# Expert lookup: other places for the similarity products, two of the weight applications and some small operations

**Trace summary.** The page is one execution under the profiler, slowest core; times in us unless marked ns, Lnnn a source line. Parts: engine busy times, 40 slices in busy tenths (PEclk is TensorE's granted clock), DMA queues, the critical chain, the costliest instruction groups (busy, mean ns, idle before and its releaser), DMA issues. The chain is left out here.

```text
span 4297.2 us, 100170 instructions
## 1 busy us (share of the span) xinstructions
PE 3735.4 (87%) x36411; PEld 2453.6 (57%) x36411; DVE 3355.6 (78%) x10999; ACT 2056.9 (48%) x2322; POOL 102.7 (2%) x142
## 2 busy tenths in 40 slices
PE   5899627999989999999899994888888888888888
PEld 3688524333333333333333353777777887777778
DVE  4122354888878887888788867999999999999995
ACT  2011122477777776777677742333333333333332
POOL 0200210000000000000000000000000000000000
PEclk8799868799999999999999997899888999998989
DMA  2478634101010101010101030000000000000000
GB/s 107 188 291 297 213 136 110 42 2 18 2 19 2 18 2 19 2 18 2 19 2 18 2 109 26 7 16 15 12 12 12 12 12 12 12 12 12 13 15 11
DMA packets 95395, 198.49 MB, mean 46 GB/s; under 512 B 16192, under 2 KB 75880, under 8 KB 81768
## 3 DMA queue, kind: packets, MB, share of 16 engines
q1 hardware_dynamic: 84448, 168.40, 12.7%
q0 software_dynamic: 4608, 12.59, 0.9%
q10 hardware_dynamic: 6048, 13.63, 0.9%
HBM read 154.74 MB, written 39.85 MB: 45 GB/s over the span
## 5 line engine op out<-in xcount | busy, mean ns | idle before, releaser
L1083 DVE TENSOR_REDUCE mxc<-sq 128x1 f32<-128x512 f32 (+2 forms) x2402 | 1457.3, 641 | 314.5 <-PE sq L1139 169.8
L1006 ACT ACTIVATE pT<-st,abias_pair 128x1024 f32<-128x1024 f32 (+1 forms) x1159 | 1228.5, 1067 | 396.5 <-PE st L1157 249.8
L1139 PE MATMUL sq<-ka,qa 54*128 54x512 f16 (+2 forms) x2402 | 862.5, 377 | 47.4 <-DMA qa<-in_qspec 25.2
L1157 PE MATMUL st<-qa,ka 54*128 54x512 f16 (+1 forms) x2318 | 797.3, 375 | 55.3 <-issue 24.1
L1184 PE MATMUL o<-pT,vpair 128*32 128x256 f32 x8728 | 703.5, 394 | 2.2
L1157 PEld LDWEIGHTS st<-qa,ka 54*128 54x128 f16 x2318 | 203.3, 93 | 625.5 <-issue 479.9
L1615 PE MATMUL ps_up<-arena,G 128*128 128x256 f32 x2048 | 474.1, 394 | 25.1 <-DVE G L1792 25.1
L1574 PE MATMUL ps_down<-xh_t,arena 128*128 128x128 f32 x4096 | 472.8, 276 | 5.4 <-ACT G L1641 5.4
L1574 PEld LDWEIGHTS ps_down<-xh_t,arena 128*128 128x128 f32 x4096 | 466.8, 193 | 12.8 <-ACT G L1641 11.1
L1615 PEld LDWEIGHTS ps_up<-arena,G 128*128 128x128 f32 x2048 | 403.4, 198 | 86.4 <-DVE G L1792 28.5
L1666 ACT ACT_TABLE_LOAD x32 | 41.1, 1283 | 637.0 <-PE ps_up L1615 637.0
(11 more groups left out here) (251 smaller groups left out, 4384.8 us busy)
## 6 DMA issues: line engine op xcount, KB each, us to landing
w<-in_w SPq DMA_DIRECT2D x80, 1024.0 KB
kq<-halves SPq DMA_DIRECT2D x8, 1024.0 KB, 3.9
ka<-kq SPq DMA_DIRECT2D x54, 128.0 KB
qa<-kq SPq DMA_DIRECT2D x54, 128.0 KB
sorted_x<-blank SPq DMA_DIRECT2D x5, 1024.0 KB, 9.0
xs<-sorted_x SPq DMA_DIRECT2D x40, 128.0 KB
sorted_y<-y ACTq DMA_DIRECT2D x40, 128.0 KB, 1.7
x_rows<-in_x SPq DMA_DIRECT2D x4, 1024.0 KB, 9.5
```

What stands on the lines that cost most here:

```text
L1006: nc.scalar.activation(pT[s % 4][:, :, q0:], st[:, s % 2, :, q0:], ACT.Exp, bias=abias[u][:, hd, kt:kt + 1]).then_inc(c_exp.sem, 1)
L1083: nc.vector.tensor_reduce(mxc[b % 2][:, hd, a, k:k + 1], sq[:, n % 2, 0:w], AXX, ALU.max).then_inc(c_max.sem, 1)
L1139: last = mm(sq[:, n % 2, 0:w], m.qa[uu][used, q:q + P], m.ka[uu][used, k * QB:k * QB + w], start=True, stop=(k < b))
L1157: last = mm(st[:, s % 2, j, q0:], m.ka[u][used, kt * P:(kt + 1) * P], m.qa[u][used, b * QB + q0:(b + 1) * QB], start=True, stop=(r < 0))
```

**Starting point.**

| what | value |
|---|---|
| time, median of 3 runs (lowest to highest) | 4303.65 us (4302.01 to 4312.39) |
| profiled execution: time, span | 4298.87 us, 4297.2 us |
| busy over the span: PE, DVE, ACT, POOL | 87%, 78%, 48%, 2% |
| stretch 3000 to 3500 us (within the lookup), busy: PE, DVE, ACT, POOL | 435.30, 478.85, 179.12, 4.86 us |
| the same stretch: granted TensorE clock | 0.89 |
| `ps_down` products, PE busy over the span | 472.8 us |
| `ps_up` products, PE busy over the span | 474.1 us |
| first and last `high` (L1707, one for each tile) start at | 2642.4 and 4230.9 us |

**Computes.**

```python
q = (gate @ wq.T)...                       # rows of 256, 8 heads
sim = jnp.einsum('pbnhd,hkpd->pbnhk', q, keys)     # 2 x 8 lists of 64 similarities a row
sx, ix = jax.lax.top_k(sim[0], TOPK)       # first search: 16 of 64, in 16 lists
sy, iy = jax.lax.top_k(sim[1], TOPK)
all_scores = (sx[..., :, None] + sy[..., None, :]).reshape(B, N, HEADS, TOPK * TOPK)
all_indices = (ix[..., :, None] * NUM_KEYS + iy[..., None, :]).reshape(...)
scores, pk = jax.lax.top_k(all_scores, TOPK)       # second search: 16 pairs a head
indices = jnp.take_along_axis(all_indices, pk, axis=-1)
wd, wu = table_down[indices], table_up[indices]
h = jax.nn.gelu(jnp.einsum('bnd,bnhkd->bnhk', xn, wd), approximate=False) * jax.nn.softmax(scores, axis=-1)
out = jnp.einsum('bnhk,bnhkd->bnd', h, wu)
...
x = x + s * silu(out)
```

**Change tried.** Four edits, all in the lookup. (1) TensorE's similarity products of tile i+1, four pairs of a half and a row block, move from ahead of the decoding of tile i-1 to between the `ps_pick` parts: two ahead of part 2, one ahead of part 3, one ahead of part 5; parts 2 and 3 move ahead of the offset products. (2) VectorE's applications 0 and 1 move into the second search, behind its second `max` and behind its last `max_index`, and the later ones move up by one place or two. (3) The copies of rows and columns give a semaphore of their own (`c_tt`), and TensorE's next writes into `ps_t` wait for that, not for the two copies behind them. (4) The conversion of the indices (`key`) goes from VectorE to ScalarE; the differences `rise`, the product with the gate, the residual's addition and the subtraction ahead of the exponential go from VectorE to GpSimd. ScalarE's exponential goes ahead of its copy of the similarities.

```diff
@@ -1468,7 +1468,9 @@
     c_S = Count(mem, "sims_copied", 1)
     c_val = Count(mem, "keys_found", 1, 1)
     c_top = Count(mem, "pairs_found", 1, 1)
-    c_rise = Count(mem, "rises_given", 1, 1)
+    c_key = Count(mem, "keys_converted", 1)
+    c_rise = Count(mem, "rises_given", 1)
+    c_below = Count(mem, "scores_below_best", 1)
     c_wide = Count(mem, "rises_widened", 1)
     c_e = Count(mem, "weights_exponential", 1)
...
@@ -1479,6 +1481,7 @@
     c_wt = Count(mem, "weights_transposed", 1)
     c_wh = Count(mem, "upper_parts_copied", 1)
     c_turn = Count(mem, "choice_transposed", 1)
+    c_tt = Count(mem, "rows_columns_widened", 1, 1)
     c_tc = Count(mem, "choice_copied", 1, 1)
     c_ab = Count(mem, "one_hots_made", 1)
...
@@ -1544,14 +1547,16 @@
             pe.sem_inc(c_sims.sem, 1)
             pe.sem_inc(c_o.sem, 1)
 
-            def sims(i):
-                wait(pe, c_xs, i, 16)
-                wait(pe, c_S, i - 1, 1)
-                for h in range(2):
-                    for c in range(CC):
-                        last = mm(ps_s[:, h * 512:(h + 1) * 512], xs[:, c, :], m.wk[:, c, h * 512:(h + 1) * 512],
-                                  start=(c == 0), stop=(c == CC - 1))
-                last.then_inc(c_sims.sem, 1)
+            def sims(i, lo, hi):
+                if lo == 0:
+                    wait(pe, c_xs, i, 16)
+                    wait(pe, c_S, i - 1, 1)
+                for part in range(lo, hi):
+                    h, c = divmod(part, CC)
+                    last = mm(ps_s[:, h * 512:(h + 1) * 512], xs[:, c, :], m.wk[:, c, h * 512:(h + 1) * 512],
+                              start=(c == 0), stop=(c == CC - 1))
+                if hi == 2 * CC:
+                    last.then_inc(c_sims.sem, 1)
 
             def pick(i, lo, hi):
...
@@ -1576,15 +1581,13 @@
                         last.then_inc(c_h.sem, 1)
                 if spread:
                     wait(pe, c_dec, i - 1, 1)
-                    wait(pe, c_tc, i - 2, 1)
+                    wait(pe, c_tt, i - 2, 1)
                     for a in range(TOP):
                         last = mm(ps_t[:, 2, :], prod[:, 1, a, :], m.scaled[:, 0, :],
...
                     wait(pe, c_oc, i - 3, 1)
                     nc.tensor.transpose(ps_w, wgt[:, :], m.ident[:, :]).then_inc(c_wt.sem, 1)
-                if ahead:
-                    sims(i + 1)
                 if spread:
                     wait(pe, c_high, i - 1, 1)
...
@@ -1598,15 +1601,27 @@
                 if finish:
                     wait(pe, c_ab, i - 2, 1)
                     pick(i - 2, 0, 2)
+                if ahead:
+                    sims(i + 1, 0, 2)
+                if finish:
+                    pick(i - 2, 2, 3)
+                if ahead:
+                    sims(i + 1, 2, 3)
+                if finish:
+                    pick(i - 2, 3, 4)
                 if keys:
                     wait(pe, c_past, i, 1)
-                    wait(pe, c_tc, i - 1, 1)
+                    wait(pe, c_tt, i - 1, 1)
                     for a in range(TOP):
                         last = mm(ps_t[:, 3, :], m.scaled[:, a, :], past[:, a, :] if a else pos16[:, :],
...
                     last.then_inc(c_off.sem, 1)
                 if finish:
-                    pick(i - 2, 2, NP)
+                    pick(i - 2, 4, 5)
+                if ahead:
+                    sims(i + 1, 3, 4)
+                if finish:
+                    pick(i - 2, 5, NP)
                     wait(pe, c_w, i - 2, NP)
                     wait(pe, c_oc, i - 3, 1)
...
@@ -1615,7 +1630,7 @@
                         last = mm(ps_o[:, 0:C], G[:, j, :], m.up[:, j, :], start=(j == 0), stop=(j == JJ - 1))
                     last.then_inc(c_o.sem, 1)
 
-            sims(0)
+            sims(0, 0, 2 * CC)
             for i in range(2):
                 step(i, True)
...
@@ -1626,6 +1641,7 @@
             act.sem_inc(c_g.sem, c_g.credit)
             act.sem_inc(c_oc.sem, 1)
             act.sem_inc(c_tc.sem, 1)
+            act.sem_inc(c_tt.sem, 1)
 
             def copy_sims(i):
...
@@ -1644,6 +1660,9 @@
                     wait(act, c_wt, i - 1, 1)
                     nc.scalar.copy(whT[:, :], ps_w).then_inc(c_wh.sem, 1)
                 if keys:
+                    wait(act, c_val, i, 1)
+                    nc.scalar.copy(key[:, :, 1:, :].rearrange("p s a h -> p s h a"),
+                                   idx[:, :, :].rearrange("p (s h) a -> p s h a", s=2)).then_inc(c_key.sem, 1)
                     wait(act, c_rise, i, 1)
                     nc.scalar.copy(m.steps[:, :, :, :].rearrange("p s a (h k) -> p (s a h) k", k=TOP),
...
@@ -1651,15 +1670,16 @@
                 if spread:
                     wait(act, c_turn, i - 1, 1)
                     nc.scalar.copy(rowX[:, :, :], ps_t[:, 0, :].unsqueeze(2).broadcast_to([P, P, RL]))
-                    nc.scalar.copy(colX[:, :, :], ps_t[:, 1, :].unsqueeze(2).broadcast_to([P, P, JL]))
+                    nc.scalar.copy(colX[:, :, :], ps_t[:, 1, :].unsqueeze(2).broadcast_to([P, P, JL])
+                                   ).then_inc(c_tt.sem, 1)
                     wait(act, c_wh, i - 1, 1)
                     nc.scalar.copy(whX[:, :, :], whT[:, :].unsqueeze(2).broadcast_to([P, P, JL]))
                     nc.scalar.copy(wlX[:, :, :], ps_wl.unsqueeze(2).broadcast_to([P, P, JL])).then_inc(c_tc.sem, 1)
+                if keys:
+                    wait(act, c_below, i, 1)
+                    nc.scalar.activation(e[:, :, :], e[:, :, :], ACT.Exp).then_inc(c_e.sem, 1)
                 if ahead:
                     copy_sims(i + 1)
-                if keys:
-                    wait(act, c_top, i, 1)
-                    nc.scalar.activation(e[:, :, :], e[:, :, :], ACT.Exp).then_inc(c_e.sem, 1)
                 if finish:
                     wait(act, c_o, i - 2, 1)
...
@@ -1673,9 +1693,24 @@
             def step(i, peeled):
                 keys, spread, finish, ahead, close = stages(i, peeled)
                 if close:
+                    wait(pool, c_oc, i - 3, 1)
+                    wait(pool, c_rows, i - 3, 32)
+                    nc.gpsimd.tensor_tensor(s1[:, :], s1[:, :], gate[:, :], ALU.mult).then_inc(c_fin.sem, 1)
+                    wait(pool, c_fin, i - 3, 1)
+                    nc.gpsimd.tensor_tensor(x1[:, :], x1[:, :], s1[:, :], ALU.add).then_inc(c_fin.sem, 1)
+                if keys:
+                    wait(pool, c_key, i, 1)
+                    nc.gpsimd.tensor_tensor(rise[:, :, :, :], key[:, :, 1:, :], key[:, :, 0:TOP, :],
+                                            ALU.subtract).then_inc(c_rise.sem, 1)
+                if close:
                     wait(pool, c_fin, i - 3, 2)
                     pool.dma_start(out_t[:, bass.ds(i - 3, 1), :], x1[:, :]).then_inc(c_k.sem, 16)
-
+                if keys:
+                    wait(pool, c_top, i, 1)
+                    nc.gpsimd.tensor_tensor(e[:, :, :], best[:, :, :], best[:, :, 0:1].broadcast_to([P, PH, TOP]),
+                                            ALU.subtract).then_inc(c_below.sem, 1)
+
+            pool.wait_ge(zeroed, 1)
             run(pool, step)
 
...
@@ -1684,7 +1719,6 @@
             vec.sem_inc(c_val.sem, 1)
             vec.sem_inc(c_top.sem, 1)
             vec.sem_inc(c_dec.sem, 1)
-            vec.sem_inc(c_rise.sem, 1)
             vec.sem_inc(c_w.sem, c_w.credit)
             v.memset(key[:, :, 0, :], 0.0).then_inc(zeroed, 1)
...
@@ -1706,7 +1740,7 @@
                 wait(vec, c_second, i, 1)
                 v.tensor_scalar(high[:, :], ps_t[:, 2, :], float(JJ), None, ALU.is_ge).then_inc(c_high.sem, 1)
 
-            def find(i, fill, split_before, gated, added):
+            def find(i, fill, split_before):
@@ -1731,18 +1765,12 @@
                     last = v.max_index(out=idx[:, g, 8:16], in_max=val[:, g, 8:16], in_values=S[:, g, :])
                 ch.link(last)
                 vec.sem_inc(c_val.sem, 1)
-                gated()
-                ch.start(v.tensor_copy(key[:, :, 1:, :].rearrange("p s a h -> p s h a"),
-                                       idx[:, :, :].rearrange("p (s h) a -> p s h a", s=2)))
                 for a, n, rows in ((0, 16, 1), (1, 8, 1), (2, 5, 1), (3, 4, 1), (4, 3, 1), (5, 2, 3), (8, 1, 8)):
                     o = cand[:, :, FIRST[a]:FIRST[a] + n * rows].rearrange("p h (r n) -> p h r n", n=n)
...
                         val[:, PH:, 0:n].unsqueeze(2).broadcast_to([P, PH, rows, n]), ALU.add)
                 ch.link(last)
-                v.tensor_tensor(rise[:, :, :, :], key[:, :, 1:, :], key[:, :, 0:TOP, :],
-                                ALU.subtract).then_inc(c_rise.sem, 1)
-                added()
                 split_before()
                 vec.sem_inc(gates, 1)
...
@@ -1757,31 +1785,32 @@
                 vec.sem_inc(gates, 1)
                 for h in range(PH):
                     last = v.max(out=best[:, h, 8:16], in_=cand[:, h, :])
-                ch.link(last)
```

(31 more changed lines are left out.)

**Outcome.** Run time went down by 1.4%.

The changed kernel took 4244.01 us in the median of 4 runs (4235.44 to 4249.76), the kernel before 4303.68 us beside it: a ratio of 0.9856, 95% interval 0.9834 to 0.9877, or 59.7 us less. The first and the last `high` lie 1525.5 us apart (2655.56 to 4181.05) where they lay 1588.5 us apart, so the lookup itself gave 63 us. In the profiled execution its first `high` came 13 us later than before, out of unchanged stages ahead of it (the attention's score products end their last group at 2545 us instead of 2530), so its span shows less than the lookup gave.

The account below looks back on a forecast made before the run. VectorE was taken to set the lookup's pace, busy 478.85 of 500 us. Savings of 1.4, 0.3 and 0.2 us make 1.9 us a tile, 59 us over 31 tiles; less 10 us leaves 49 us and 4255 us, range 4236 to 4280.

Parts of the forecast that it names:

- Work off VectorE, 1.4 us a tile: Lookup, VectorE: gate product and cast 0.68 us, `rise` and residual addition 0.54, subtraction before the exponential 0.2 leave it.
- All of it lies on VectorE's path: Lookup: all the savings lie on VectorE's path, so they count in full, 1.9 us a tile, 59 us over 31 tiles.
- Two links filled, 0.3 us: Lookup, VectorE: applications now fill two links of dependent work, each bounded by 0.33 us idle; 0.3 us for both.
- shorter waits of the applications, 0.2 us: Lookup: with shorter TensorE idle and picks mostly at full clock, VectorE's applications wait less, 0.2 us a tile.
- 10 us off for waits at `high` and for late offsets: Lookup: VectorE waits at `high` where the clock falls during up products, offsets may come a little late; 10 us off.
- The way to the other side, by the detour of `rise`: Lookup: `rise` over ScalarE and GpSimd makes VectorE's product wait 2.4 us a tile, about 4319 us; chance of slower 0.05.

**Why the time was forecast rightly, and the reason only in part.**

The prediction had the changed kernel at 4255 us, in a range of 4236 to 4280; it took 4244.01 us, 0.9856 of the time before (0.9834 to 0.9877).

**The main cause.** A step of the lookup is a loop through two engines: VectorE's last application of weights releases TensorE's up products, behind them come the down products and the second products (the part of the decoding that `high` compares), and these release VectorE's comparison `high`, from which VectorE goes on to the next last application. The change shortened a step from 51.28 to 48.98 us where nothing is delayed: 1.62 us between the last application and `high` (33.26 to 31.64 us), by the small operations that left VectorE, and 0.67 us between `high` and the last application (18.02 to 17.35 us), by the new order. Together they give more than apart: with the small operations moved and nothing else, the kernel gained 0.24%, with the new order and the small operations left on VectorE 0.59%, with both 1.44%.

What ties the small operations to the order is TensorE's granted clock. In most steps before, TensorE's second products ended 2.81 us ahead of `high`; with the small operations moved 1.2 us of that are left, and up products that begin at half clock take 1.4 to 3.0 us more than the 14.08 us at full clock. In a kernel with the small operations moved and the row and column copies on a semaphore of their own, but the similarity products and applications at their old places, every group of up products took 16.63 us, `high` waited 1.50 us a step and the gain was 0.27%. That the clock is what takes the gain away was shown by a run that only added TensorE work to this kernel: 13 products more a step, whose results nothing reads, set in TensorE's gaps, brought 17 of 20 groups of up products to 14.08 us, the step from 51.20 to 49.95 us and the time from 0.9973 to 0.9908 of the time before.

The order counts for itself too. With the similarity products alone put back to their old place in the changed kernel, the gain was down to 0.22%: of 2.2 us that a step then took over an undelayed one, 1.47 us lay between `high` and the last application, where the first application waited 1.04 us for its picks, and only 0.74 us on the other side, where `high` waited behind up products of 15.90 us that began at a clock of 0.50.

**"Work off VectorE, 1.4 us a tile."** The step's sign held, its size was a little low, and one of its terms was empty. The gate product, the cast, `rise` and the addition were counted at 1.22 us and gave 1.62: `cand` starts 14.36 us behind the first `max`, not 15.22, which is 0.86, and `high` starts 1.02 us behind `cand`, not 1.78, which is 0.76; the idle behind the first search fell from 0.33 to 0.15 us, and `cand` itself took 1.02 us from start to start instead of 1.24, which together is the 0.40 us not counted. Why `cand` became shorter is not shown. The subtraction ahead of the exponential was counted at 0.2 us and gave nothing: with GpSimd doing it, VectorE's comparison beside it took 1.47 us instead of 1.23, and with the subtraction back on VectorE an undelayed step was 48.93 us against 48.98.

**"All of it lies on VectorE's path."** This is the step that failed, though the total does not show it. VectorE was the busiest engine, but the moved work lies in the half of the loop in which TensorE runs beside it, and TensorE had 2.81 us to spare there in most steps before, and 0.04 us where its up products took 16.98 us. With the moved work alone, a step should have gone from 51.28 to 49.66 us; it was 51.17 us in the mean, since VectorE waited in many steps for the offsets (up to 1.1 us) and for TensorE's second products (up to 1.3 us). In the changed kernel the saving did come through, in full in 12 of 21 steps, because the same change also moved the similarity products. The forecast had the fuller TensorE as a term of 0.2 us a tile, for applications that wait less; in truth the place of the similarity products decided over about 52 us of the 60 (0.9978 with them back, 0.9856 with the change). The forecast did name the wait at `high` where the clock falls, and its 10 us for it held; that it came to so little is the work of the new place of the similarity products, which the forecast did not credit with it. So far the total is luck: the edit on which the saving hung happened to be there.

**"Two links filled, 0.3 us, and shorter waits of the applications, 0.2 us."** A little low, with 0.5 us in all: the half between `high` and the last application gave 0.67 us, although the subtraction, which lay there too, gave nothing. The applications' waits fell from 0.33 to 0.16 us a step, close to the 0.2 forecast, so the rest, about 0.5 us, is left for the two links.

**"10 us off for waits at `high` and for late offsets."** Right in size. The changed kernel's undelayed step is 48.98 us, its mean 49.26; 0.28 us over 31 steps is 9 us, and it comes from steps in which the up products took 15.5 to 17.1 us. The offsets cost nothing.

**The way to the other side, by the detour of `rise`.** The prediction feared that the longer way of `rise` over ScalarE and GpSimd would make VectorE wait for the widened steps. The delay is real, at another wait, and was hidden by the new order. With the small operations moved alone, the offset products waited 3.29 us for the last of ScalarE's copies and VectorE 1.11 us for the offsets. When they waited only for the copies that they need, that wait was gone, but the step stayed at 51.20 us, since the half clock then reached into the up products. In the changed kernel the narrower semaphore is worth nothing: with the old one it took 4243.42 us in a single run, against 4244.01.

**What stays open.** Which pattern of work and idle lets the clock fall was not settled: it fell in one run in which the first gap had been filled and no gap ahead of the up products was over 1.1 us. Nor is it known why three kernels with the similarity products at their old place took 51.20 us in every step, although their halves differ (18.82 and 32.38 us in one, 18.09 and 33.11 us in two): what one half saved, longer up products in the other took back.

**What to carry to other kernels.**

Where two engines release each other in turn, read a step in the halves between the hand-overs, and ask of each half what the other engine has to spare there before a saving is counted; two edits that give 0.24% and 0.59% alone gave 1.44% together. When work leaves the busiest engine, look at what the next one's clock does in the rows: here TensorE's gaps, and which products fall into the half clock behind them, decided over much of the gain, and work that may be done at any time is well placed in such gaps. A small operation that goes to an engine that contends with the first may give nothing.

**What the runs showed of the hardware.**

Adding work to TensorE made the kernel faster: 13 products a step in its gaps raised the granted clock from 0.86 to 0.98 between 3000 and 4000 us and took 0.65% off the time. The Trainium skill, "TensorE: Matmul & The Clock Gate", section "What's actually happening", says that the clock is set by how busy TensorE has recently been; the trace agrees, with these two clocks. A higher mean clock alone does not pay: 21 products a step also brought it to 0.98, but an application then waited 1.9 us for the picks behind them and the time stayed at 0.9997 of the time before; 11 products in the first gap alone brought it to 0.90, left the up products at 16.63 us, and the time at 0.9995.

A VectorE comparison of two operands in the core's memory went from 1.23 to 1.47 us while a GpSimd subtraction of 0.39 us ran beside it, in all 32 tiles, and back to 1.23 us without it. The Trainium skill, "SBUF — State Buffer", section "SBUF: two separate sides", states that a VectorE operation with two such inputs and a GpSimd operation that reads this memory shut each other out; the trace agrees that they hinder each other, at a cost of 0.24 us. A wait for the whole subtraction, which began 0.003 us ahead of the comparison, would have cost 0.39 us; the measured 0.24 us decides, as far as a GpSimd span, which is rough in the profile, can be read.

The conversion of the indices (128x256, unsigned integers to 16-bit floats) took 1.33 us on ScalarE; on VectorE it had taken 0.34 us from start to start.
